# Graph network on one core: the edge errands of the node pass cut into short pieces and placed at the end of VectorE's step

## What was changed

VectorE's errand moves from the middle of the step to its end, behind the scales of the third normalisation. The neighbours of an edge are no longer written to a row in DRAM and read back by columns: four DMAs move them between partitions. Columns that have to become rows in DRAM are transposed in 32x32 blocks by VectorE and stored in blocks, and read back in that way. The scans run in pieces of 1024 elements, one at a step, the compare and the transpose in halves. GpSimd scatters five tiles of records at a step in place of four, from the pass's first step on; the other queues begin two to three steps earlier. Cut to its core:

```diff
@@ -611,7 +611,8 @@
...
-    prev, nxt, keep, last, lastc, far, sel, valid, spot, cntc = (cuth(ET) for _ in range(10))
+    prev, nxt, last, lastc, far, sel, valid, spot = (cuth(ET) for _ in range(8))
+    keep, rel, keepT, relT = (cuth(64) for _ in range(4))
@@ -678,66 +678,74 @@
...
-    def by_edge(row):
-        return row.rearrange("(t q) -> q t", q=P)
+    def turned_blocks(row, buf):
+        for b in range(2):
+            n = min(32, ET - 32 * b)
+            for j in range(4):
+                yield (row[b * 32 * P:(b * 32 + n) * P].rearrange("(t q) -> t q", q=P)
+                       [:, 32 * j:32 * (j + 1)], buf[32 * j:32 * j + n, 32 * b:32 * (b + 1)])
+
+    CH, SP_GAP = 1024, 18
 
     def errands_sp(sp):
-        for j, (rec_d, rec3, row_d, col) in enumerate(
-                ((m.rec_d, srec3, m.row_d, m.dstc), (m.rec2_d, srec32, m.row2_d, m.srcc))):
+        for j, (rec_d, rec3, row, col) in enumerate(
+                ((m.rec_d, srec3, m.row_d[2, 0:EP], m.dstc), (m.rec2_d, srec32, m.row2_d[1, 0:EP],
+                                                              m.srcc))):
             sp.wait_ge(moved[j], ET * 16)
+            sp.wait_ge(cleared, 1)
             sp.dma_start(rec3, rec_d.rearrange("(t q) c -> q t c", q=P)).then_inc(loaded[j], 16)
             yield
-            sp.wait_ge(cleared, 1)
             sp.wait_ge(cols[j], 1)
-            sp.dma_start(row_d[0:1, 0:1], ends[0:1, 0:1]).then_inc(wrote[j], 16)
-            sp.dma_start(row_d[0:1, EP + 1:EP + 2], ends[0:1, 1:2]).then_inc(wrote[j], 16)
-            sp.dma_start(by_edge(row_d[0, 1:EP + 1]), col[:, 1:ET + 1],
-                         allow_slow_non_contiguous=True).then_inc(wrote[j], 16)
+            sp.dma_start(prev[1:P, :], col[0:P - 1, 1:ET + 1]).then_inc(back[j], 16)
+            sp.dma_start(prev[0:1, 1:ET], col[P - 1:P, 1:ET]).then_inc(back[j], 16)
+            sp.dma_start(nxt[0:P - 1, :], col[1:P, 1:ET + 1]).then_inc(back[j], 16)
+            sp.dma_start(nxt[P - 1:P, 0:ET - 1], col[0:1, 2:ET + 1]).then_inc(back[j], 16)
+            yield
             if j == 0:
-                sp.dma_start(m.row_d[2:3, EP:EP + 1], ends[0:1, 2:3]).then_inc(wrote[0], 16)
-                sp.dma_start(by_edge(m.row_d[1, 0:EP]), m.relc[:, :],
-                             allow_slow_non_contiguous=True).then_inc(wrote[0], 16)
+                sp.wait_ge(rel_out, 1)
+                for to, frm in turned_blocks(m.row_d[1, 0:EP], relT):
+                    sp.dma_start(to, frm).then_inc(rel_wrote, 16)
+                sp.dma_start(m.row_d[2:3, EP:EP + 1], ends[0:1, 2:3]).then_inc(rel_wrote, 16)
+                yield
+            sp.wait_ge(flags[j], 1)
+            for to, frm in turned_blocks(row, keepT):
+                sp.dma_start(to, frm).then_inc(kept[j], 16)
             yield
-            sp.wait_ge(wrote[j], 80 if j == 0 else 48)
-            sp.dma_start(prev, by_edge(row_d[0, 0:EP]),
-                         allow_slow_non_contiguous=True).then_inc(back[j], 16)
-            sp.dma_start(nxt, by_edge(row_d[0, 2:EP + 2]),
-                         allow_slow_non_contiguous=True).then_inc(back[j], 16)
-            yield
-            sp.wait_ge(flags[j], 1)
-            sp.dma_start(by_edge(row_d[2 - j, 0:EP]), keep,
-                         allow_slow_non_contiguous=True).then_inc(kept[j], 16)
-            yield
-            sp.wait_ge(kept[j], 16)
+            sp.wait_ge(kept[j], 128)
             if j == 0:
+                sp.wait_ge(rel_wrote, 144)
                 sp.wait_ge(cleared, 3)
                 sp.dma_start(m.big[0:R, 3 * EP:4 * EP + 1],
                              m.row_d[2, 0:EP + 1].partition_broadcast(R)).then_inc(keeps, 16)
                 sp.dma_start(sL[0:R, :], m.row_d[1, 0:EP].partition_broadcast(R))\
                     .then_inc(rel_in, 16)
-                for _ in range(10):
+                for _ in range(SP_GAP):
                     yield
         sp.wait_ge(counted_all, 1)
         sp.dma_start(kp, m.row2_d[1:2, 0:EP]).then_inc(kp_in, 16)
+        for _ in range(EP // CH + 1):
+            yield
+        sp.wait_ge(run_out, 1)
+        sp.dma_start(m.row2_d[2:3, 0:EP], running).then_inc(run_wrote, 16)
         yield
-        yield
-        sp.wait_ge(running_out, 1)
-        sp.dma_start(m.row2_d[2:3, 0:EP], running).then_inc(running_wrote, 16)
-        yield
-        sp.wait_ge(running_wrote, 16)
-        sp.dma_start(cntc, by_edge(m.row2_d[2, 0:EP]),
-                     allow_slow_non_contiguous=True).then_inc(running_in, 16)
+        sp.wait_ge(run_wrote, 16)
+        for frm, to in turned_blocks(m.row2_d[2, 0:EP], keepT):
+            sp.dma_start(to, frm).then_inc(run_in, 16)
 
     def errands_pool(pool):
         pool.memset(ends[:, 0:2], -5.0)
         pool.memset(ends[:, 2:4], 0.0)
+        for b in (prev, nxt):
+            pool.memset(b, -5.0)
+        for b in (keep, rel, keepT):
+            pool.memset(b, 0.0)
...
         for j, (rec_d, w) in enumerate(((m.rec_d, RW), (m.rec2_d, 8))):
             for k in range(ET):
                 pool.indirect_dma_start(
                     rec_d[:, :], bass.IndirectOffsetOnAxis(ap=m.ranks[j][:, k:k + 1], axis=0),
                     m.recs[j][:, w * k:w * k + w], None).then_inc(moved[j], 16)
-                if k % 4 == 3:
+                if k % 5 == 4:
                     yield
             if j == 0:
                 pool.wait_ge(moved[0], ET * 16)
@@ -750,9 +758,10 @@
         def flag(j, col, out):
-            dve.wait_ge(back[j], 32)
-            dve.tensor_tensor(keep, col[:, 1:ET + 1], prev, ALU.is_equal)
+            dve.wait_ge(back[j], 64)
+            dve.tensor_tensor(keep[:, 0:ET], col[:, 1:ET + 1], prev, ALU.is_equal)
             link(dve.tensor_tensor(last, col[:, 1:ET + 1], nxt, ALU.not_equal))
+            link(dve.transpose(keepT, keep))
...
@@ -760,13 +769,12 @@
 
         dve.wait_ge(loaded[0], 16)
         dve.tensor_copy(m.dstc[:, 1:ET + 1], srec3[:, :, 1])
+        dve.tensor_copy(rel[:, 0:ET], srec3[:, :, 2])
         link(dve.tensor_copy(m.relc[:, :], srec3[:, :, 2]))
         dve.sem_inc(cols[0], 1)
         yield
-        yield
-        flag(0, m.dstc, m.posidx)
-        yield
-        dve.wait_ge(cleared, 1)
+        link(dve.transpose(relT, rel))
+        dve.sem_inc(rel_out, 1)
...
+        flag(0, m.dstc, m.posidx)
+        yield
         yield
         dve.wait_ge(cleared, 3)
         dve.wait_ge(rel_in, 16)
-        link(dve.tensor_scalar(sA[0:R, :], sL[0:R, :], m.part[0:R, :], None, ALU.is_equal))
+        dve.wait_ge(keeps, 16)
+        for z in range(2):
+            w = slice(z * EP // 2, (z + 1) * EP // 2)
+            link(dve.tensor_scalar(sA[0:R, w], sL[0:R, w], m.part[0:R, :], None, ALU.is_equal))
+            yield
+        for a in range(0, EP, CH):
+            link(dve.tensor_tensor_scan(sF[0:R, a:a + CH], sK[0:R, a:a + CH], sA[0:R, a:a + CH],
+                                        sF[0:R, a - 1:a] if a else 0.0, ALU.mult, ALU.add))
+            yield
+        for a in range(EP, 0, -CH):
+            w = slice(a - 1, a - CH - 1 if a > CH else None, -1)
+            link(dve.tensor_tensor_scan(sA[0:R, w], keep_next[:, w], sF[0:R, w],
+                                        sA[0:R, a:a + 1] if a < EP else 0.0, ALU.mult, ALU.max))
+            yield
+        link(dve.transpose(sF[0:32, 0:EP // 2], sA[0:32, 0:EP // 2]))
         yield
-        dve.wait_ge(keeps, 16)
-        link(dve.tensor_tensor_scan(sF[0:R, :], sK[0:R, :], sA[0:R, :], 0.0, ALU.mult, ALU.add))
+        link(dve.transpose(sF[0:32, EP // 2:EP], sA[0:32, EP // 2:EP]))
         yield
-        link(dve.tensor_tensor_scan(sA[0:R, ::-1], keep_next[:, ::-1], sF[0:R, ::-1], 0.0,
-                                    ALU.mult, ALU.max))
-        yield
-        to_edge_major(dve, link, sA, sF, cnt)
+        blocks = sF[0:32, :].rearrange("p (t j c) -> p t j c", j=4, c=32)
+        for j in range(4):
+            done = dve.tensor_copy(by8(cnt[32 * j:32 * j + 32, :]), blocks[:, :, j, 0:8])
+        link(done)
         dve.sem_inc(counted_all, 1)
-        yield
         link(dve.tensor_tensor(mixes, oh, cnt, ALU.mult))
         link(dve.tensor_reduce(sel, by8(mixes), AX_X, ALU.add))
         link(dve.tensor_scalar(sel, sel, 1.0, None, ALU.max))
...
                 link(dve.tensor_tensor(by8(mixes), by8(oh),
                                        comp[:, b, :].unsqueeze(1).to_broadcast([P, ET, R]), ALU.mult))
                 link(dve.tensor_reduce(to4[:, :, b], by8(mixes), AX_X, ALU.add))
-                if b % 2:
-                    yield
             dve.tensor_tensor(to4, to4, bc(sel, NB), ALU.mult)
+            yield
         dve.tensor_copy(spot, srec3[:, :, 5])
...
-        yield
         dve.wait_ge(loaded[1], 16)
         link(dve.tensor_copy(m.srcc[:, 1:ET + 1], srec32[:, :, 0]))
         dve.sem_inc(cols[1], 1)
         yield
-        yield
         flag(1, m.srcc, m.to_node)
         yield
         yield
-        yield
```

(34 more changed lines are left out.)

## The program it belongs to

```python
h = relu(layernorm(x)); x = x + gat(h, edges)          # attention over edges and self loops
h = relu(layernorm(x)); x = x + block_rgcn(h, edges)   # 8 relations, block-diagonal weights
h = relu(layernorm(x)); x = x + basis_rgcn(h, edges)   # 4 bases, mean per (relation, target), twice
h = relu(layernorm(x)); x = x + sage(h, edges)         # x @ W1.T + mean of neighbours @ W2.T
```

## Baseline

| what | value |
|---|---|
| median of three runs | 2330.6 us |
| the profiled execution's own time | 2341.32 us |
| its span | 2339.6 us |
| TensorE matmuls busy | 1713.0 us (73%) |
| VectorE busy | 1469.7 us (63%) |
| ScalarE busy | 767.6 us (33%) |
| GpSimd busy | 825.0 us (35%) |

### One profiled run, no edit

The page is one execution under the profiler, slowest core; times in us unless marked ns, Lnnn a source line. Parts: engine busy times, 40 slices in busy tenths (PEclk is TensorE's granted clock), DMA queues, the critical chain, the costliest instruction groups (busy, mean ns, idle before and its releaser), DMA issues. The chain is left out here.

```text
span 2339.6 us, 24656 instructions
## 1 busy us (share of the span) xinstructions
PE 1713.0 (73%) x7424; PEld 1183.1 (51%) x7424; DVE 1469.7 (63%) x3860; ACT 767.6 (33%) x1349; POOL 825.0 (35%) x632
## 2 busy tenths in 40 slices
PE   3662689874878999899255459999699969994333
PEld 2452566653656777677133245665355535553223
DVE  4894677764888877775388847564266627874222
ACT  0011556643545766565022134443111101111000
POOL 0001555542544333332755251200631042322776
PEclk9995899997989999999555579999899979997667
DMA  4003334478723489442444131111421121111322
GB/s 116 0 0 95 131 143 160 155 88 111 155 108 143 169 145 185 147 160 117 124 138 138 60 117 63 63 37 37 131 76 54 45 81 53 61 50 41 127 88 76
DMA packets 145696, 233.36 MB, mean 100 GB/s; under 512 B 77451, under 2 KB 103060, under 8 KB 139669
## 3 DMA queue, kind: packets, MB, share of 16 engines
q1 hardware_dynamic: 123180, 175.48, 26.6%
q0 software_dynamic: 22400, 56.46, 8.3%
HBM read 92.23 MB, written 142.04 MB: 100 GB/s over the span
## 5 line engine op out<-in xcount | busy, mean ns | idle before, releaser
L1930 PE MATMUL PS<-xs,big 128*128 128x512 f32 x640 | 286.0, 601 | 0.0
L888 POOL TENSOR_TENSOR xs<-xs,bias_b 128x1024 f32<-128x1024 f32 (+1 forms) x40 | 92.7, 2317 | 441.3 <-ACT xs L451 441.3
L1047 PE MATMUL PS<-w,hT 128*128 128x272 f32 x632 | 170.0, 415 | 47.2 <-DVEq L928 34.8
L496 PE MATMUL PS<-hT,wr 128*128 128x512 f32 (+1 forms) x400 | 189.5, 619 | 18.7 <-ACT hT L982 16.5
L1930 PEld LDWEIGHTS PS<-xs,big 128*128 128x128 f32 x640 | 120.9, 194 | 138.1 <-issue 138.1
L469 PE MATMUL PS<-ident,big 128*128 128x128 f32 x400 | 65.8, 319 | 162.3 <-DMA big<-H_d,srec 114.3
L487 PE MATMUL PS<-wr,h 128*128 128x256 f32 x628 | 145.6, 385 | 22.3 <-ACT h L1003 22.1
L1047 PEld LDWEIGHTS PS<-w,hT 128*128 128x128 f32 x632 | 124.0, 202 | 73.2 <-DVEq L928 36.0
L1059 PE MATMUL PS<-w1t,h 128*128 128x256 f32 x628 | 157.9, 398 | 0.6 <-ACT h L982 0.6
L469 PEld LDWEIGHTS PS<-ident,big 128*128 128x128 f32 x400 | 55.3, 165 | 177.5 <-DMA big<-H_d,srec 118.3
L487 PEld LDWEIGHTS PS<-wr,h 128*128 128x128 f32 x628 | 116.6, 191 | 45.1 <-issue 30.8
(11 more groups left out here) (265 smaller groups left out, 3624.2 us busy)
## 6 DMA issues: line engine op xcount, KB each, us to landing
xt_d<-xh SPq DMA_DIRECT2D x39, 1056.0 KB
xs<-in_x SPq DMA_DIRECT2D x39, 512.0 KB, 4.3
hn_d<-xh SPq DMA_DIRECT2D x39, 512.0 KB, 2.6
yn_d<-xh SPq DMA_DIRECT2D x39, 512.0 KB, 3.0
out<-xs SPq DMA_DIRECT2D x39, 512.0 KB, 2.9
hn_d<-big SPq DMA_DIRECT2D x10, 512.0 KB, 4.8
hn_d<-h SPq DMA_DIRECT2D x10, 512.0 KB, 3.8
rt_d<-big SPq DMA_DIRECT2D x10, 512.0 KB, 2.7
```

The source lines that it names most:

```text
L496: last = pe.matmul(ps[:, f * 512:f * 512 + n * P], w[:, c * D + f * P:c * D + (f + 1) * P], hT[:, c * 512:c * 512 + n * P], start=(c == 0) ...
L888: pool.tensor_tensor(out, x, row.unsqueeze(1).to_broadcast([P, n, D]), ALU.add)\
L1047: last = pe.matmul(ps[:, i * 512:i * 512 + WX], hT0[:, c * 512 + t * P:c * 512 + (t + 1) * P], m.w0[:, c * WX:(c + 1) * WX], start=(c == 0 ...
L1930: last = pe.matmul(ps[:, z * 512:(z + 1) * 512], rT[g % 2][:, c * 512 + t * P:c * 512 + (t + 1) * P], wb[:, c * NB * D + z * 512:c * NB * ...
```

## Expected

TensorE was taken to set the node pass's pace, losing time where errands hold VectorE beyond its slack. Removed 51 us, plus 11, minus 7 of costs, gave net 55 us: 2275 us predicted, range 2245 to 2305.

## On the chip

Faster: a run takes 2.9% less time than it did.

The changed kernel takes 2264.98 us (median of four runs, 2259.78 to 2269.91), beside 2331.73 us for the kernel before in the same comparison. The ratio is 0.9709, with a 95% interval of 0.9683 to 0.9735: 66.75 us faster. The profiled execution took 2269.91 us, with a span of 2268.2 us.

The account below looks back on a forecast made before the run.

Parts of the forecast that it names:

- The detour of the neighbours through DRAM: Node pass, 520 to 560 us: fetching neighbours from the next partition a step earlier removes 27 us of lost TensorE work.
- each of three scans: Node pass: a scan over 5120 elements holds VectorE 10.8 us; dividing the three removes 8 us each.
- mostly fit in the slack: Scan pieces of 1024, estimated 2.2 us, mostly fit VectorE's slack; some 16 steps grow, about 4 us together.
- transfers issued in the step that waits for them: Cost in the node pass: three errands whose transfer is issued in the step waiting for it, about 1 us each.
- the divided transpose and the rows of the second sort: Node pass: with the late record load, these give perhaps 11 us more.
- VectorE's errand at the end of the step delaying the next step: Feared slower case: the next step's first sums are delayed, no slack takes it; kernel ends at 2345 us; slower 0.07.
- five scatters stall VectorE longer than four: Part of the same feared case: five scatters a step stall VectorE longer; kernel ends at 2345 us; slower 0.07.

## Afterwards

### Why the forecast of 55 us came close to the 66.75 us measured, though two of its steps were wrong

**The main cause.** The largest part of the 66.75 us is one that the forecast did not have: with five scatters of edge records at a step in place of four, GpSimd comes later to its two sums over 1024 elements (2.4 us each), and in 8 of 14 steps with scatters they no longer run while VectorE works out the scales of the first two normalisations. Where they do, one of VectorE's operations on 128x4 elements, which takes 0.16 us alone, lasts 2.2 us beside one of the sums and up to 5.3 us beside both, until they are over. The three scale operations lost 48 us of busy time with the change (162.4 to 114.4 us). Put alone into the kernel before, and begun two steps earlier as in the change, the five scatters make it 36.7 us faster; with four and the same early begin the changed kernel is 39.8 us slower, at 2304.76 us. That the order of the engines does this and not the number of scatters is shown by a kernel with four scatters and one added wait, which holds GpSimd's sums back until the scales are done: it falls from 2304.76 to 2228.91 us, and the three operations to 40.4 us together.

The Trainium skill states, in "GPSIMD Engine Reference" under Specifications, that GpSimd shares its SBUF interfaces with VectorE and contends with VectorE's instructions in a 2-port mode or with two SBUF inputs. The traces agree: the held scale operations have two inputs in SBUF, while sums of VectorE with one input in PSUM stay at 1.22 us beside the same GpSimd work. In the kernel with VectorE's errand in the middle of the step, a copy and a multiply-add with constants, which have one tensor input each, are held too: 5.40 and 4.82 us in place of 0.19 and 0.18 us. In the other direction a sum of GpSimd takes 11.82 us beside a 10.80 us scan with two inputs in SBUF.

**The detour of the neighbours through DRAM was sized rightly.** The forecast read 27 us from the work that TensorE missed between 520 and 560 us, where VectorE waits 30.4 us for a row that is written and read back element by element. With the neighbours moved between partitions as the one change, the kernel before is 26.9 us faster, with 13 to 36 us by the interval, and its step of 50.0 us takes 23.4 us. That the two numbers agree to 0.1 us is chance; the wait and its cause are shown. The Trainium skill's "DMA: Bandwidth & Descriptors", under Rules for kernel authors, advises joining many small transfers into large ones; this case agrees, as with the neighbours' moves as the one change the packets under 512 bytes fell from 77451 to 47243 over the whole program while the wait vanished.

**The scans were right in kind; their size is not settled.** The forecast took 8 us as lost to each of three scans, 24 us in all, and 2.2 us for a piece of one. Pieces measure 2.3 us. With each scan whole again, at the end of the step of its last piece, the kernel takes 2282.71 us, so that the division is worth 17.7 us there; the intervals of the two ratios (0.9746 to 0.9844, and 0.9683 to 0.9735 for the changed kernel) leave room for 24 us. The three long steps take 26.8 to 28.1 us where a step without an errand takes 18.5 us.

**The step that failed most is that pieces "mostly fit in the slack", for 4 us in all.** VectorE has slack in a step, but in the change as it was made not at the step's end. A piece of 2.3 us there makes a step of 19.6 us out of 18.5 us, and the coefficients make steps of 24.9 and 26.1 us. With the errand put back into the middle of the step, and the second sort's transfers issued a step earlier, the kernel takes 2232.1 us, 32.9 us less than the change as it was made; some 4 us of that may be the two waits of 3.1 and 0.9 us that go with the earlier transfers. The traces show two things that differ; how the 32.9 us divide between them was not measured. One is VectorE's one wait in a step for ScalarE's root: a piece ahead of it shortens it from 2.40 to 0.42 us, a piece behind it leaves it whole. The other is GpSimd again: its sum holds an operation of the errand at the step's end for 2.77 us where it takes 0.75 us in the middle, and in the middle the three scale operations take 10.8 us less. The place is not dear by itself either: with GpSimd's sums held back by the added wait, and the errand still at the step's end, the steps with a piece take 18.5 us by their median, while those with coefficients stay at 23.6 and 26.2 us. So the slack for the pieces was there, and GpSimd's sums, which hold VectorE for 2.2 us even in steps without scatters, took it.

**The other terms.** The forecast gave 3 us to transfers issued in the step that waits for them; the trace has two such waits, 4.0 us together. The wait of 9.8 us for the records is gone because the sync queue now begins one step ahead of VectorE (steps 8 and 9; both began at 11 before), and not because of the errand's place: with the errand back in the middle there is no such wait either, and with the five scatters alone in the kernel before it stays, at 10.5 us. What the wait's end is worth was not tried by itself, nor were the divided transpose and the rows of the second sort, to which the forecast gave perhaps 11 us together with it.

**The sum.** About -37 to -40 us for the order against GpSimd, -27 for the detour, -18 for the pieces, -10 for the records and about +33 for the place make -59 to -62 us, close to the 66.75 us measured; but the parts were measured in different surroundings and need not add up. About 16 us of the loss at the step's end, 15 pieces at 1.1 us, stand in the 18 us and again in the 33 us, and the 33 us contain some of GpSimd's collisions. The forecast was near by luck: a loss of about 29 us more than it allowed and a gain of 37 to 40 us that it did not see nearly cancel. One way in which it feared a slower kernel, VectorE's errand at the end of the step delaying the next step, does happen, and is in the 33 us. Its fear that five scatters stall VectorE longer than four was the wrong way round: five were the cheaper number here.

### What to carry to other kernels

When the same small instruction has means of 160 and 700 ns in one profile, look at what another engine does while it is slow; a wait that reorders two engines can be worth more than the work taken away (75.9 us here). An errand on an engine in a pipeline does better ahead of the engine's own wait, where it eats idle time, than behind it (32.9 us here), at least while another engine takes the slack behind it. Columns of single elements through DRAM held up the step that waited for them (30.4 us here); moved between partitions, the neighbours were not waited for.

### What the runs showed of the hardware

- GpSimd's elementwise sums stopped VectorE's operations with two SBUF inputs for their whole length: 0.16 us became up to 5.3 us beside two sums of 2.36 us that follow each other at once. Sums of VectorE with one input in SBUF and the other in PSUM kept their time beside them (1.22 us for 128x1024).
- One SBUF input alone was no protection: with the errand in the middle of the step a copy of 128x40 elements took 5.40 us in place of 0.19 us, and a multiply-add with constants 4.82 us in place of 0.18 us, each until GpSimd's second sum was over.
- The reverse holds too: a 2.36 us sum of GpSimd took 11.82 us beside a scan of 10.80 us, though the scan used 8 partitions only.
- Whether the engines collided hung on a microsecond: one scatter more, 0.97 us with a 0.3 us gap, kept them apart in 8 of 14 steps with scatters, and with four scatters in none of 18.
